# First layer of a two-layer transformer step: feed-forward products at a round's head, first loads on two queues

**Profile.** One profiled execution on the slowest core, in us unless ns is written; L12 is line 12 of the kernel. 1 busy time (PEld: TensorE's weight loads), 2 busy tenths in 40 slices (PEclk: granted clock), 3 DMA queues, 4 the chain that ended last, 5 costly groups with the idle time before them and its releaser, 6 DMA issues. The chain is left out here.

```text
span 1088.4 us, 12247 instructions
## 1 busy us (share of the span) xinstructions
PE 808.9 (74%) x3584; PEld 377.7 (35%) x3584; DVE 867.6 (80%) x1154; ACT 565.4 (52%) x888; POOL 633.3 (58%) x385
## 2 busy tenths in 40 slices
PE   3659778788797857478888789788788787843745
PEld 1122333333333323334444445345444444401211
DVE  2547878879778554689989999998897998785997
ACT  1122334333342353457777797777776877733320
POOL 1021121211221376328979979579989889499995
PEclk9859898898998897769999999999999999655565
DMA  4987568576572047352982864747848748426411
GB/s 130 223 192 164 148 149 218 166 174 194 143 161 81 15 127 210 118 150 54 250 234 80 222 193 118 199 128 183 245 108 213 211 92 203 117 54 137 77 17 35
DMA packets 85023, 161.48 MB, mean 148 GB/s; under 512 B 12603, under 2 KB 54748, under 8 KB 76636
## 3 DMA queue, kind: packets, MB, share of 16 engines
q1 hardware_dynamic: 73692, 152.26, 54.0%
q0 software_dynamic: 11264, 8.43, 4.5%
HBM read 116.26 MB, written 31.80 MB: 136 GB/s over the span
## 5 line engine op out<-in xcount | busy, mean ns | idle before, releaser
L1729 POOL TENSOR_TENSOR hs<-hs,c_rep 128x1024 f32<-128x1024 f32 x123 | 323.6, 2647 | 80.6 <-DVE hs L1988 79.8
L1980 DVE TENSOR_TENSOR p_s_du<-p_s_du,b_rep 128x512 f32<-128x512 f32 x256 | 174.3, 681 | 27.5 <-PE p_s_du L2098 27.2
L2098 PE MATMUL p_s_du<-block_in,spread 96*128 96x512 bf16 x256 | 110.2, 438 | 108.7 <-DVE hs L1988 108.5
L1988 DVE TENSOR_TENSOR_SCAN hs<-slots,p_s_du 128x512 f32<-128x512 f32 x108 | 131.8, 1220 | 10.8
L831 DVE TENSOR_TENSOR value_prod<-p_eb_y_acc,v 128x512 f32<-128x512 f32 x128 | 83.8, 683 | 39.3 <-PE p_eb_y_acc L1133 38.8
L1988 DVE TENSOR_TENSOR_SCAN hs<-steps,p_s_du 128x512 f32<-128x512 f32 x88 | 107.4, 1220 | 9.1 <-DVE p_s_du L1980 0.5
L1763 POOL DMA_INDIRECT y_xr<-moe_sums,position x64 | 103.8, 1622 | 11.6 <-issue 9.7
L522 POOL TENSOR_TENSOR sc<-ex,ex_part 128x1024 f32<-128x1024 f32 x8 | 17.0, 2128 | 156.8 <-ACT ex_part L647 156.8
L2112 PE MATMUL p_eb_y_acc<-hs,gather 128*32 128x512 f32 x512 | 83.7, 731 | 23.0 <-POOL hs L1729 18.7
L2098 PEld LDWEIGHTS p_s_du<-block_in,spread 96*128 96x128 bf16 x256 | 25.8, 102 | 203.6 <-DVE hs L1988 166.4
L807 DVE TENSOR_TENSOR score_prod<-qb,p_k_misc 128x2048 f32<-128x2048 f32 x32 | 72.4, 2282 | 12.1 <-issue 6.4
(11 more groups left out here) (203 smaller groups left out, 1756.1 us busy)
## 6 DMA issues: line engine op xcount, KB each, us to landing
qb<-rq_rows SPq DMA_DIRECT2D x32, 1024.0 KB, 14.7
steps<-dt_rows SPq DMA_DIRECT2D x22, 1024.0 KB, 7.9
wm<-in_wmoe SPq DMA_DIRECT2D x46, 384.0 KB, 5.6
slots<-dt_rows SPq DMA_DIRECT2D x10, 1024.0 KB, 7.9
moe_rows<-zeros SPq DMA_DIRECT2D x8, 774.0 KB, 5.9
stack<-ex_part SPq DMA_DIRECT2D x96, 64.0 KB
block_in<-y_part SPq DMA_DIRECT2D x192, 32.0 KB
xg<-moe_rows SPq DMA_DIRECT2D x22, 258.0 KB, 4.9
```

Of the source, the lines that this page charges most:

```text
L1729: nc.gpsimd.tensor_tensor(hs[:, n:n + 2], hs[:, n:n + 2], c, ALU.mult)\
L1980: nc.vector.tensor_tensor(p_du[:, k % 2], p_du[:, k % 2], b_rep[p][:, order[k][3]], ALU.mult).then_inc(dbu_done.sem, 1)
L1988: nc.vector.tensor_tensor_scan(hs[:, n % NA], decay_of(b, k), p_du[:, k % 2], 0.0, ALU.mult, ALU.add).then_inc(scanned.sem, 1)
L2098: nc.tensor.matmul(p_du[:, k % 2], spread[:, i], block_in[:, (2 * b + s) % NB, j], start=True, stop=True).then_inc(du_full.sem, 1)
```

**Starting point.**

| what | value |
|---|---|
| median of 3 runs | 1089.49 us (1085.48 to 1103.04) |
| the profiled execution: its own time / its span | 1090.16 us / 1088.4 us |
| busy PE, DVE, ACT, POOL | 808.9 us (74%), 867.6 us (80%), 565.4 us (52%), 633.3 us (58%) |
| span of one round of the first layer, rounds 4 to 7 | 44.0 to 44.3 us |

**Reference program.**

```python
xn = _layernorm(x)                                   # x: (8, 512, 128)
# attention of layer 0
q = xn @ Wq + bq
kv = (xn @ Wdown + bdown) @ Wup + bup                # latent of 32
k, v = split(kv.reshape(B, T, H, 2 * Dh)); q, k = rope(q), rope(k)
att = softmax(einsum('bthd,btgd->bthg', q, k) / sqrt(Dh))     # 16 x 16 per token
attn = einsum('bthg,btgd->bthd', att, v).reshape(B, T, D) @ Wout + bout
# feed-forward of layer 0, hidden 384, int weights times 1/127
h = silu(xn @ wg.T) * (xn @ wu.T)
x1 = x + attn + h @ wd.T
...
# layer 1: rmsnorm, gated state-space mixer, top-2 of 8 experts plus a shared one
```

**Change tried.** In the first layer:

- The first two of the three gate and up products of batch b - 1 move from the second half of round b to its head, into the two banks of `p_s` (the scores' banks) instead of `p_a`; the third stays in the second half, a little earlier. ACT's `gate` and DVE's `hidden` follow them. For batch 1, the first pair is put at the end of round 1.
- The normalization of batch b + 2 is moved: DVE's `statistics` and `shift_mean` come ahead of the products with v, POOL's `root` comes ahead of its work on the parts, and PE's `turn_x` comes before `project_out`. In round 1, ACT normalizes batch 3 before `second_part`.
- The first loads are split: seven stay on SP's queue under a semaphore of their own, the others are issued by ACT, ahead of all its work; DVE's copies of integer weights follow after `rope_q(1)`.
- The loads of the second layer's weights move from behind round 1's queries to round 2, behind round 3's queries and the parts of batch 2 in SP's list.

```diff
--- before.py
+++ after.py
@@ -312,11 +312,12 @@
     p_a0, p_a1 = p_a[:, 0], p_a[:, 1]
...
 
+    loaded_first = outer.enter_context(nc.semaphore("loaded_first"))
     loaded0 = outer.enter_context(nc.semaphore("loaded0"))
     setup = outer.enter_context(nc.semaphore("setup"))
-    small_loads = [(ident[:], "c_ident"), (wq[:], "wq"), (wdown[:], "wdown"), (wup[:], "wup"), (wout[:], "wout"),
-                   (bq[:], "bq"), (bdown[:], "bdown"), (rope[:], "c_rope"),
-                   (sum_d[:], "c_sum_d"), (sum_g[:], "c_sum_g"), (sum_e[:], "c_sum_e"),
+    first_loads = [(ident[:], "c_ident"), (wdown[:], "wdown"), (bdown[:], "bdown"), (wq[:], "wq"), (bq[:], "bq"), (rope[:], "c_rope"),
+                   (wup[:], "wup")]
+    small_loads = [(sum_d[:], "c_sum_d"), (sum_e[:], "c_sum_e"), (sum_g[:], "c_sum_g"), (wout[:], "wout"),
                    (wg_i, "wg"), (wu_i, "wu"), (wd_i, "wd"), (over_d_f, "c_over_d"), (spread_f, "c_spread"),
...
     SETUP = 6
@@ -401,10 +402,8 @@
         start(sp, [*x_in, rq_out, *qb_in, stacked, xr_out, xt2_out, ht2_out])
...
             sp.dma_start(x[:, -1 % NX], x_d[0]).then_inc(x_in[0].sem, 16)
-            for tile, name in small_loads:
-                source = io[name].rearrange("r i c -> r (i c)") if name == "c_spread" else io[name]
-                sp.dma_start(tile, source).then_inc(loaded0, 16)
-            sp.dma_start(bout[:], io["bout"].to_broadcast([128, D])).then_inc(loaded0, 16)
+            for tile, name in first_loads:
+                sp.dma_start(tile, io[name]).then_inc(loaded_first, 16)
             for b in (2, 3, 4):
...
 
@@ -455,9 +454,6 @@
         def main(layer1):
...
             repeat_q(1)
-            for tile, source in layer1_loads:
-                sp.dma_start(tile, source).then_inc(w_loaded, 16)
-            sp.dma_start(wtap[:], io["taps"].unsqueeze(0).to_broadcast([128, CONV, DI])).then_inc(w_loaded, 16)
             for b in range(1, B + 2):
...
                     repeat_q(b + 1)
@@ -468,6 +464,10 @@
                         layer1["load_ht"](n)
...
                     stack_parts(b)
+                if b == 2:
+                    for tile, source in layer1_loads:
+                        sp.dma_start(tile, source).then_inc(w_loaded, 16)
+                    sp.dma_start(wtap[:], io["taps"].unsqueeze(0).to_broadcast([128, CONV, DI])).then_inc(w_loaded, 16)
                 if b > 1 and b + 3 <= B:
...
                     hold(sp)
@@ -564,21 +564,21 @@
             root(1)
...
             for b in range(1, B + 1):
-                if 1 <= b - 2:
-                    second_root(b - 2)
                 if b == 1:
...
                     add_bias(b + 1)
+                if 1 <= b - 2:
+                    second_root(b - 2)
                 if b == B:
...
                     send(0, range(0, 6))
+                if b + 2 <= B:
+                    root(b + 2)
                 first_rest(b)
...
                 third_part(b)
-                if b + 2 <= B:
-                    root(b + 2)
                 if b == B:
...
             layer1["steps"](1, 0, 0)
@@ -654,7 +654,7 @@
             act.wait_ge(gate_full.sem, gate_full.at(b, f + 1))
...
                 act.wait_ge(acc_full.sem, acc_full.at(b - 1))
-            nc.scalar.activation(hid[:, f], p_a1[:], ACT.Silu, scale=1.0 / 127.0).then_inc(gated.sem, 1)
+            nc.scalar.activation(hid[:, f], p_s[:, 0] if f < 2 else p_a1[:], ACT.Silu, scale=1.0 / 127.0).then_inc(gated.sem, 1)
 
...
             act.wait_ge(pre_full.sem, pre_full.at(b, 1))
@@ -673,13 +673,18 @@
                 .then_inc(eg_done.sem, 1)
         def main(layer1):
+            for tile, name in small_loads:
+                source = io[name].rearrange("r i c -> r (i c)") if name == "c_spread" else io[name]
+                nc.scalar.dma_start(tile, source).then_inc(loaded0, 16)
+            nc.scalar.dma_start(bout[:], io["bout"].to_broadcast([128, D])).then_inc(loaded0, 16)
             normalize(1)
-            act.wait_ge(loaded0, 16 * n_small)
+            act.wait_ge(loaded_first, 16 * len(first_loads))
             act.wait_ge(made, MADE)
...
             copy_latent(1)
+            normalize(2)
             copy_v(1)
-            normalize(2)
+            act.wait_ge(loaded0, 16 * n_small)
             copy_xt(2)
...
             for b in range(1, B + 2):
@@ -688,6 +693,10 @@
                     layer1["convolved"](1, 0)
...
                     layer1["silu_u"](1, 0)
+                if b > 2:
+                    gate(b - 1, 0)
+                if old:
+                    gate(b - 1, 1)
                 if after:
...
                 if pre:
@@ -716,23 +725,22 @@
                     first_part(b)
...
                     layer1["copy_xd"](1)
-                if b == 3:
+                if b == 4:
                     act.wait_ge(w_loaded, 16 * (len(layer1_loads) + 1))
...
                 if old:
-                    gate(b - 1, 0)
+                    gate(b - 1, 2)
                 if after:
...
                     layer1["dt_in"](1, 0)
+                if b == 1:
+                    normalize(3)
+                    gate(1, 0)
                 if new:
                     second_part(b)
-                if old:
-                    gate(b - 1, 1)
                 if after:
                     layer1["gated"](2, 1)
-                if old:
-                    gate(b - 1, 2)
                 if last:
...
                     layer1["silu_z"](1, 0)
@@ -740,7 +748,8 @@
                     layer1["one_more"](1)
...
                 if b + 2 <= B:
-                    normalize(b + 2)
+                    if b > 1:
+                        normalize(b + 2)
                     copy_xt(b + 2)
...
 
@@ -833,7 +842,7 @@
         def hidden(b, f):
...
             dve.wait_ge(gated.sem, gated.at(b, f + 1))
-            nc.vector.scalar_tensor_tensor(hid[:, f], p_a0[:], 1.0 / 127.0 ** 2, hid[:, f],
+            nc.vector.scalar_tensor_tensor(hid[:, f], p_s[:, 1] if f < 2 else p_a0[:], 1.0 / 127.0 ** 2, hid[:, f],
                                            ALU.mult, ALU.mult).then_inc(hidden_done.sem, 1)
         def divide(b):
@@ -970,6 +979,9 @@
             statistics(1)
...
             statistics(2)
+            shift_mean(2)
+            dve.wait_ge(loaded_first, 16 * len(first_loads))
+            rope_q(1)
             dve.wait_ge(loaded0, 16 * n_small)
...
             nc.vector.tensor_copy(wu[:], wu_i).then_inc(setup, 1)
@@ -977,17 +989,19 @@
             nc.vector.tensor_copy(over_d[:].rearrange("p i c -> p (i c)"), over_d_f).then_inc(setup, 1)
...
             nc.vector.tensor_copy(spread[:].rearrange("r i c -> r (i c)"), spread_f).then_inc(setup, 1)
-            rope_q(1)
             rope_k(1)
-            shift_mean(2)
             for b in range(1, B + 2):
...
                     score_products(b, 0)
+                if old:
+                    hidden(b - 1, 0)
                 if pre:
...
                     score_products(b, 1)
+                if old:
+                    hidden(b - 1, 1)
                 if pre:
...
                 if after:
@@ -1018,20 +1032,21 @@
                     maximum(b, 1)
...
                     less_maximum(b, 1)
+                if b + 2 <= B:
+                    statistics(b + 2)
                 if old:
...
                         value_products(b - 1, n)
-                        if n in (8, 11, 14):
-                            hidden(b - 1, (n - 8) // 3)
+                        if n == 7 and b + 2 <= B:
+                            shift_mean(b + 2)
                         if after and n == 7:
                             layer1["third_part"](1, 1)
+                    hidden(b - 1, 2)
                     divide(b - 1)
-                if b + 2 <= B:
-                    statistics(b + 2)
+                elif b + 2 <= B:
+                    shift_mean(b + 2)
                 if new:
                     denominators(b)
-                if b + 2 <= B:
-                    shift_mean(b + 2)
                 if old:
...
                 if b == B - 1:
@@ -1074,6 +1089,7 @@
             pe.wait_ge(lat_copied.sem, lat_copied.at(b))
...
             pe.wait_ge(rden_done.sem, rden_done.at(b - 2))
+            pe.wait_ge(turned.sem, turned.at(b - 1))
             nc.tensor.matmul(p_a1[:], wq[:, 1], xt[:, b % NT], start=True, stop=True).then_inc(q_full.sem, 1)
         def project_k(b):
@@ -1090,6 +1106,9 @@
             pe.wait_ge(products.sem, products.at(b, i + 1))
...
                 pe.wait_ge(exp_done.sem, exp_done.at(b - 1))
+                pe.wait_ge(gated.sem, gated.at(b - 1, 2))
+            if i == 2:
+                pe.wait_ge(hidden_done.sem, hidden_done.at(b - 1, 2))
             j, e = divmod(i, 2)
...
                 pe.wait_ge(begin["u_taken"].sem, begin["u_taken"].at(1, j + 1))
@@ -1146,22 +1165,26 @@
             ins.then_inc(valued.sem, 1)
         def ffn_gate(b, f):
-            if f:
```

(45 more changed lines are left out.)

**After the run.** The edit saved 2.5% of the run time.

The changed kernel takes 1060.86 us (median of 10 runs, 1055.86 to 1069.91), the kernel before 1089.84 us in the same comparison. The ratio of the runs is 0.975, with a 95% interval from 0.9709 to 0.9791: 2.5% faster. The profiled execution took 1058.75 us with a span of 1057.0 us, 31.4 us less than the span of before.

What follows compares the result with a forecast made beforehand. DVE was taken to set the first layer's pace. Gains of 22 (rounds 2 to 7), 4 (rounds 8 and 9), 3 (start) and 5 us (end of round 1) sum to 34: 1089.5 - 34 = 1055.5, predicted 1056 us, range 1042 to 1073.

Steps and rivals of the forecast that it cites:

- DVE sets the pace: First layer: DVE is busy 36.1 of a round's 44.3 us, so at most about 8 us a round can be won.
- Of the 5.6 us of waits in the second half 1.5 to 2 us remain: Second half of rounds 2 to 7: moving four of six products out gains about 3.7 us a round, 22 us.
- PE has no long gap in the head and keeps the high clock: Round's head, clock 0.70 before: x's transposes ahead of the output projection and four products behind it should fill PE.
- The strongest way to the other side: Head: TensorE stays at the low clock, DVE waits there, time stays about 1085 us; within 2% had chance 0.16.
- Rounds 8 and 9 give 4 us: Rounds 8 and 9, which also wait for the second layer's first steps: perhaps 4 us gained.
- Start 3 us and end of round 1 5 us: Start: two load queues gain 3 us; end of round 1: root and third queries move ahead of DVE's waits, 5 us.
- The second layer shifts as a whole: Second layer: nothing is computed less, so it should only move earlier, with no gain of its own in the sum.

**Why the prediction was right, and where it was off.**

**The outcome.** 1056 us was predicted, with a range from 1042 to 1073 us and a chance of 0.80 for faster by over 2%; 1060.9 us was measured, a ratio of 0.975. Of the 34 us forecast, the profiled executions show 31.4 us and the medians 29.0 us. That the sum came so close is in part luck: the rounds 2 to 7 and the start gave 9.1 us less than forecast (16.2 for 22 us, 4.75 for 8 us), and the last two rounds and the second layer 6.4 us more (7.6 for 4 us, 2.8 for 0 us).

**The main cause.** Four of the six feed-forward products of a batch left the second half of the round, where DVE waited for PE behind them. In round 6 DVE's waits fell by 3.4 us (spread heads 4.1 to 2.5 us, hidden products 1.5 to 0.3 us, last sum 1.2 to 0.6 us) and the round from 44.3 to 40.6 us. Two measurements separate the products' place from the clock. With the loads and the earlier normalization but all six products in the second half, and with PE's idle time in the head filled by repeated products, round 6 stood at the same granted clock of 0.96 as in the changed kernel and took 42.94 us in place of 40.59 us; there the waits of 1.5 and 1.2 us were still as before. And in rounds 8 and 9, where no normalization is left to move, the products at the head alone took 102.1 us, the earlier normalization alone 108.2 us, both 101.1 us, and the kernel before 108.7 us. With that amount of PE work put back into the second half and the head left as changed, the kernel took 1091.1 us, as long as before (ratio 0.9994), but of the 23.8 us that its rounds 3 to 7 lost to the changed kernel only about half is the work itself (2.2 us a round, 11 us, read from DVE's waits in one round); the rest is put down to more time at the low clock.

**Why it takes both parts.** In rounds 3 to 6 the products' place pays only together with the earlier normalization, by way of TensorE's clock. Each was run with the loads but without the other: the products at the head took 1105.5 us (ratio 1.0152), the earlier normalization 1097.4 us (ratio 1.0057), both together 1060.9 us (0.975). With the products alone, PE comes out of a wait of 2.8 us for the normalized x at the low clock, and DVE waited 6.2 us in the head for the first pair. With the normalization alone, PE waited 2.2 us for DVE in the head, and in three of four such rounds the clock was then at 1.2 GHz for 17 us, into the middle of the round, where DVE waited 4.8 to 6.0 us for a pair of spread heads. With both, the products fill the head, which stood at a clock of 1.00 in place of 0.70. That filling does it was shown on the kernel with the normalization alone: with its idle time in the head replaced by repeated products, three of four rounds stood at 0.96, one round went from 48.65 to 44.60 us with the clock in it from 0.51 to 0.90 (214 to 231 us), and the whole kernel from 1097.4 to 1090.5 us (ratios to the kernel before 1.0057 and 0.9965).

**Step by step.**

- *DVE sets the pace, and its idle time of 8 us a round is what can be won.* Right: DVE's busy time stayed at 867.5 us, and round 6 has 5 us idle of 40.6.
- *Of the 5.6 us of waits in the second half 1.5 to 2 us remain, so a round gains 3.7 us, six rounds 22 us.* The mechanism held, the arithmetic did not quite. Of the 5.6 us, 2.8 us remained in round 6 and more in the others; the round still gave 3.7 us because two waits outside the sum fell too, that for the last sum by 0.6 us and that for the queries in the head by 0.7 us. Rounds 3, 4, 6 and 7 gave 2.6, 3.2, 3.7 and 4.9 us, 3.6 us on the mean. The term was too large, for it took all six rounds as clean: they gave 16.2 us. Round 5 gained nothing, since 10 us at the low clock fell in its middle and DVE waited 2.7 us there; and round 2 gained 1.9 us, since DVE waited 3.9 us for the second up product in its head.
- *With the transposes of x ahead of the output projection PE has no long gap in the head and keeps the high clock.* Right for the head, whose clock rose from 0.70 to 1.00, and half right for the round: 0.92 became 0.96 or more in four of five rounds, and 0.88 in one, with the low spell in its middle. The earlier transposes alone do not do it: they moved the wait into the head's middle. The forecast did not see that the place of a low spell counts as much as its length: before, 7 us of it each round lay where DVE waited 0.7 us, and 10 us in the middle of round 5 made DVE wait 2.7 us.
- *The strongest way to the other side, four more products at half speed in the head for which DVE waits, with 1085 us.* It did not happen in the changed kernel, but it is what happens without the earlier normalization: DVE waited 6.2 us in the head for the first pair, and the kernel took 1105.5 us. The danger was seen and its price put too low (1085 us).
- *Rounds 8 and 9 give 4 us.* They gave 7.6 us. The products at the head alone gave 6.6 us there, so it is their place; of DVE's waits the one for the output projection fell most, from 5.8 to 0.3 us. The 4 us were a guess without a row, and too low.
- *Start 3 us and end of round 1 5 us.* 4.75 us in all. PE started 2.15 us earlier, and of this 1.65 us reached the first score product. ACT's 14 issues and the load of its table kept it from the first normalization until 12.4 us, but that was not what PE waited for: ACT was done at 14.08 us, and PE was released at 14.59 us by the last of the seven loads left on SP's queue. Behind round 1, the wait of 3.9 us for the third queries went, but most of it came back as a wait of 3.9 us for an up product. The load parts alone were worth nothing that can be measured (1089.1 us, ratio 0.999).
- *The second layer shifts as a whole.* Nearly: it took 2.8 us less in the profiled execution. Over all the kernels profiled here the time behind batch 8 lay between 638.9 and 647.0 us for the same instructions, so this is no effect of the change that can be told.

**What stays open.** Why a low spell comes in one round and not in the next. Waits of PE of 2.2 to 2.8 us went ahead of many spells, and filling the 2.2 us took most of them away. But one round with that wait had only a short spell, and in the changed kernel the same waits of 0.78 and 1.18 us stand in the head of rounds 3 to 6, while only round 5 had a long spell behind them (about 10 us). With the second of these waits shortened to 0.53 us it had one again; with more PE work in the second half and the same waits, three rounds had one of about 14 us. Each kernel has one profiled execution, so which rounds are struck may differ from one execution to the next; that was not measured.

**What to carry to other kernels.**

Look for PE's low-clock spells in each stage, and ask of each what waits for PE there: a spell beside slack was cheap here (7 us of it, 0.7 us of DVE's time), and a change that only removed PE's wait at that place moved the wait and the spell into the stage where DVE waits for PE. Moving work out of a stage and closing the gap at the place that takes it in may each lose alone and win together, so such a pair is built and judged as one. When a gain is forecast as so much a round, price one round in five as disturbed, as here (round 5 gained nothing). And give every term a row: the one that had none, the last two rounds, gave 7.6 us for 4.

**What the runs showed of the hardware.**

- The granted clock was at one of two levels, 1.2 and 2.4 GHz: the same pair of 512-column products took 2.07 or 1.12 us. A low spell did not end with the wait before it: behind waits of 2.18 and 0.76 us it went on for 17 us although PE was busy for 16.24 of the 17.00 us, as a window of the kernel with the loads and the earlier normalization alone shows:

```profile
214.00:231.00 17.00, 16.24 (x53) 7.29 (x50) 12.14 (x14) 6.82 (x14) 0.00 (x0) 0.51 0.83 188
```

  The Trainium skill, on the page "TensorE: Matmul & The Clock Gate", section "HAM oscillation — how this bites in real kernels", describes a loop whose products stand between DMA waits and start at the low clock each time. The kernel with the products alone at the head agrees with it, though there PE waits for ACT: 1.91 us for the latent's product behind a gap of 2.79 us, against 1.04 us for the same product in the changed kernel. That 17 us of nearly unbroken work did not bring the high clock back is not what its section "What's actually happening" would lead one to expect, where activity releases the throttle; here the measurement stands against the page.
- A DMA issued by ACT held ACT's queue for 0.38 to 1.43 us, so 14 of them kept it until 11.1 us, and the load of its table (1.28 us) came behind them, at 11.14 us in place of 2.47 us.
- How long an issue holds a queue is not fixed by the transfer: the load of `wtap` held SP's queue for 4.01 us at 40.87 us in the kernel before, and for 0.70 us at 116.14 us in the changed kernel.
